# Second experts of a two-layer transformer block: transposition and logits of the next item issued behind the down group

### What does this kernel compute?

```python
def _moe_layer(x, rw, rb, g, b, w1, b1, w2, b2):
    logits = jnp.einsum('bsh,he->bse', x, rw) + rb
    probs = jax.nn.softmax(logits, axis=-1)
    vals, idx = jax.lax.top_k(probs, K)
    vals = vals / vals.sum(axis=-1, keepdims=True)
    mu = x.mean(axis=-1, keepdims=True)
    xc = x - mu
    xhat = xc * jax.lax.rsqrt((xc * xc).mean(axis=-1, keepdims=True) + EPS)
    xe = xhat[None] * g[:, None, None, :] + b[:, None, None, :]
    h = jax.nn.gelu(jnp.einsum('ebsh,ehf->ebsf', xe, w1) + b1[:, None, None, :], approximate=False)
    y = jnp.einsum('ebsf,efh->ebsh', h, w2) + b2[:, None, None, :]
    expert_out = x[None] + y
    comb = jnp.einsum('bsk,bske->bse', vals, jax.nn.one_hot(idx, E, dtype=x.dtype))
    return jnp.einsum('bse,ebsh->bsh', comb, expert_out)
x = hidden_states
for l in range(L):
    x = _moe_layer(x, router_w[l], router_b[l], ln_g[l], ln_b[l], w1[l], b1[l], w2[l], b2[l])
```

### What does the change do?

In the loop over the steps from the fifth on, TensorE's instructions for the down group of the step before now stand ahead of the transposition and of the logits of the next item.

```diff
         for g in range(E1, NG):
             i, e = g // E1, g % E1
             more = i + 1 < ITEMS
             e1.pe_up(pe, g)
+            if g > E1:
+                e1.pe_down(pe, g - 1)
             if more and e == 2:
                 e1.pe_turn(pe, i + 1)
             if more and e == 3:
                 e1.pe_logits(pe, i + 1)
-            if g > E1:
-                e1.pe_down(pe, g - 1)
         e1.pe_down(pe, NG - 1)
```

### What did one profiled run look like?

The page is one execution under the profiler, slowest core; times in us unless marked ns, Lnnn a source line. Parts: engine busy times, 40 slices in busy tenths (PEclk is TensorE's granted clock), DMA queues, the critical chain, the costliest instruction groups (busy, mean ns, idle before and its releaser), DMA issues.

```text
span 240.8 us, 5323 instructions; the slowest of 8 cores (236.9 to 240.8 us)
## 1 busy us (share of the span) xinstructions
PE 221.3 (92%) x1873; PEld 192.2 (80%) x1873; DVE 164.9 (68%) x649; ACT 113.5 (47%) x319; POOL 73.4 (30%) x115
## 2 busy tenths in 40 slices
PE   8998988897989977999999999969879999999994
PEld 7987946563876576999999978758778999998994
DVE  2387576469746699558787775975368678767874
ACT  6422243359414762112134845954643555654562
POOL 4577323004311524003102230434015325432540
PEclk9999999999999999999999999985999999999999
DMA  6879999401700099992000040000000000000000
GB/s 159 177 182 201 201 291 337 157 1 28 251 0 1 5 321 302 308 343 122 1 3 0 4 173 3 3 0 0 3 0 1 3 1 3 0 1 3 0 14 11
DMA packets 8361, 21.75 MB, mean 90 GB/s; under 512 B 1712, under 2 KB 6064, under 8 KB 7568
## 3 DMA queue, kind: packets, MB, share of 16 engines
q1 hardware_dynamic: 7616, 20.50, 29.4%
q10 hardware_dynamic: 720, 0.92, 1.7%
HBM read 18.41 MB, written 0.13 MB: 77 GB/s over the span
## 4 chain that ended last, share of the span: by engine, by line
PE 63%; DVE 25%; issue 6%; ACT 3%; POOL 1%; DVEq 0%
PE bank L821 8%; PE bank L1324 7%; PE bank L592 7%; PE bank L1298 5%; PE bank L454 4%; PE bank L608 4%; PE bank L853 3%; PE bank L138 3%; PE bank L499 3%; PE bank L727 2%; PE bank L564 2%; DVE scores L1352 2%; PE bank L1099 2%; DVE logits_probs L1015 2%; DVE scores L1340 2%
## 5 line engine op out<-in xcount | busy, mean ns | idle before, releaser
L1308 ACT ACTIVATE scores<-bank,pars 128x128 f32<-128x128 f32 x128 | 36.5, 369 | 30.5 <-PE bank L1298 30.5
L1324 PE MATMUL bank<-e_w,scores 128*128 128x128 f32 x256 | 34.4, 278 | 1.8 <-DVE scores L1352 1.5
L1298 PE MATMUL bank<-scores,e_w 128*128 128x128 f32 x256 | 34.1, 277 | 0.0
L1324 PEld LDWEIGHTS bank<-e_w,scores 128*128 128x128 f32 x256 | 31.0, 192 | 2.4 <-issue 1.8
L1298 PEld LDWEIGHTS bank<-scores,e_w 128*128 128x128 f32 x256 | 31.3, 193 | 0.4 <-POOL scores L1252 0.2
L821 PE MATMUL bank<-qk,e_w 128*128 128x128 f32 (+1 forms) x192 | 26.0, 278 | 0.0
L821 PEld LDWEIGHTS bank<-qk,e_w 128*128 128x128 f32 (+1 forms) x192 | 22.9, 182 | 0.7 <-issue 0.3
L592 PE MATMUL bank<-e_w,mlp_w 128*128 128x256 f32 (+4 forms) x88 | 20.7, 357 | 2.9 <-DVE e_w L579 1.5
L830 ACT ACTIVATE rope_parts<-bank 128x256 f32<-128x256 f32 (+1 forms) x24 | 9.1, 380 | 26.9 <-PE bank L821 22.2
L574 ACT ACTIVATE e_w<-bank 64x256 f32<-64x256 f32 (+4 forms) x22 | 7.4, 337 | 28.2 <-PE bank L564 28.2
L592 PEld LDWEIGHTS bank<-e_w,mlp_w 128*128 128x128 f32 x88 | 14.1, 189 | 8.0 <-ACT e_w L574 5.4
(11 more groups left out here) (177 smaller groups left out, 450.0 us busy)
## 6 DMA issues: line engine op xcount, KB each, us to landing
e_w<-in_e_w SPq DMA_DIRECT2D x4, 2048.0 KB, 20.0
e_w<-in_e_w SPq DMA_DIRECT2D x4, 960.0 KB, 12.0
e_w<-kerple_shifted SPq DMA_DIRECT2D x2, 1024.0 KB, 12.4
a_w<-in_a_w SPq DMA_DIRECT2D x1, 1041.0 KB, 8.4
e_w<-in_w_qk SPq DMA_DIRECT2D x4, 256.0 KB, 6.6
e_w<-in_b_rows SPq DMA_DIRECT2D x1, 1024.0 KB, 6.0
e_w<-kerple_shifted SPq DMA_DIRECT2D x2, 256.0 KB, 4.6
w_v_o<-in_w_v SPq DMA_DIRECT2D x1, 512.0 KB, 15.4
```

Source lines behind the costliest of these rows:

```text
L1298: mm = pe.matmul(self.h_ps[g % self.UPS][:, P * fc:P * fc + P], self.w[:, i // HALVES, e, P * fc:P * fc + P], self.xe[:, g % self.XS, :], ...
L1308: op = act.activation(self.hid[:, g % self.HS, fc, :], self.h_ps[g % self.UPS][:, P * fc:P * fc + P], ACT.Gelu, bias=self.par(i // HALVES, ...
L1324: mm = pe.matmul(self.y_ps[g % 2][:, 0:P], self.hid[:, g % self.HS, fc, :], self.w[:, i // HALVES, e, F1 + P * fc:F1 + P * fc + P], start= ...
```

### What were the times without the change?

| | |
|---|---|
| time, median of 3 | 241.03 us (240.85 to 242.58) |
| the profiled execution's own time | 242.65 us |
| its span, slowest core | 240.8 us (cores: 236.9 to 240.8) |
| granted TensorE clock of the cores | 0.983 to 0.993 |
| busy: TensorE, VectorE, ScalarE, GpSimd | 92%, 68%, 47%, 30% |
| up products L1298 | 34.1 us, 256 of them |
| down products L1324 | 34.4 us, 256 of them |
| transposition L1246 | 8 of them, six in the loop of the change |

### What was expected?

The prediction took TensorE to bound the loop over the second experts, idle only before each transposition. Six waits of 0.35 us give 2.1 us; 241.0 less 2.1 is 238.9 us, range 238.0 to 240.5.

### Faster or slower?

The edit saved 0.57% of the run time.

The changed kernel takes 241.06 us (median of 20, 239.84 to 243.15), the kernel before 242.42 us beside it (median of 20, 240.85 to 243.14). The ratio is 0.9943, with a 95% interval of 0.9921 to 0.9966: faster, by 1.4 us. Of the 22 executions of the changed kernel 10 count as slow, as the cores of the first die took over 1% longer than those of the second at a lower clock; the other 12, with the profiled one among them, have a median of 240.66 us, and the ratios further down leave out executions of 260 us and more.

The account below looks back on a forecast made before the run.

Parts of the forecast that it names:

- the base of 241.0 us: Whole kernel before the change: its time taken as 241.0 us, from which the expected gain was subtracted.
- the clock of the loop: Granted clock in the loop over the second experts; the prediction did not mention it and gave it no term.
- The most likely class: Whole kernel: a time within 1% of the kernel before, given a chance of 0.58.
- TensorE sets the pace: Loop over the second experts: items repeat in 7.90 us, with TensorE idle in one place, losing 0.35 us before the transposition.
- VectorE keeps up: Weighting-to-normalisation chain, 4.6 us: starts 0.35 us earlier, transposition gets 0.9 us room; later scaling falls within 1.27 us idle.
- The term of six times 0.35 us: Loop over the second experts: covering TensorE's wait at six transpositions, 0.35 us each, was to save 2.1 us.
- moving the logits only shifts 0.14 us: TensorE in the loop: the logits' 0.14 us merely go behind the down group, with no gain or loss.

### Why was the prediction only partly right?

The main cause of the measured outcome: the change removes a wait of TensorE and shortens the loop over the second experts by 2.7 us at full clock (53.72 to 51.00 us on one core). But in the measurement that counts the granted clock fell to 0.81 for about 15 us of the loop on some cores. In the profiled execution these were two cores, whose loops took 53.45 and 53.47 us, and they were the slowest of the eight. Run again on two chips, numbered 14 and 7, where the profiled executions show no such fall, the same kernel took 239.7 us in both, against 242.4 and 242.9 us of the kernel before (ratios 0.9905 and 0.9880). In the measurement that counts it took 241.06 against 242.42 us, so 1.4 of the 2.7 us were left.

Two steps failed together: the base of 241.0 us, which was 1.4 us too low, and the clock of the loop, which was silently taken to stay at 1.00; its fall cost about 1.4 us (241.06 against 239.7 us). The gain, foretold as 2.1 us and in truth 2.7 us, made up for 0.6 us of it: 238.9 and 1.4 and 1.4 less 0.6 give the measured 241.1 us. Either error alone would have left the time inside the range. The most likely class, a change within 1%, came in (ratio 0.9943), but by luck: the working had no fall of the clock in it, and without one the same kernel gained 1.0 to 1.2%.

- That TensorE sets the pace, and waits in each item only for the transposition's input, was right. With the wait filled by two useless products ahead of the transposition the kernel took the same time (ratio 0.9987), and with the transposition alone moved behind the down group an item took 7.55 us where it had taken 7.90 us.
- That VectorE keeps up was right. VectorE scales and copies the transposed rows later than before, and the weighting of the step after still waits for TensorE, now for 0.49 us where it had 1.27 us (changed kernel, core 4):

```profile
209.88 0.35 DVE L1352 SCALAR_TENSOR_TENSOR scores<-bank,r_comb,scores 128x128 f32<-128x128 f32 x1 [0.49 <-PE bank L1324]
```

- The term of six times 0.35 us, 2.1 us, was too small: the loop lost 2.7 us. A usual item went from 7.89 to 7.48 us, 0.41 us: 0.35 us of wait, and 0.06 us since a transposition that need not wait holds up the next group for 0.11 us and not 0.17 us. One item had also taken 8.23 us in the kernel before (core 4). There VectorE pauses for 0.46 us ahead of the routing values, for a reason that was not found, and with VectorE on the chain this pause reached TensorE. It is still there in the changed kernel:

```profile
210.88 0.22 DVE L1285 SCALAR_TENSOR_TENSOR r_values<-bank,e_sigma,e_shift 128x4 f32<-128x4 f32 x1 [0.46 <-DVE e_shift L1281]
```

  but that item now takes 7.56 us: VectorE's slack takes the pause up. The prediction multiplied the gap of one item and did not add up all six.
- That moving the logits only shifts 0.14 us was wrong in part. With only the transposition moved, the logits left ahead of the down group hold it up for 0.22 us, as they come close behind the copy that they read, and the item with VectorE's pause takes 7.85 us; the loop takes 51.73 us instead of 51.00 us. In the measured times the two orders could not be told apart (0.9907 and 0.9905 on one chip); in the median core they could (236.9 and 236.2 us).
- The first step that failed was unspoken: that the clock in the loop stays at 1.00, as in the profile of the kernel before. In the profiled execution of the changed kernel it did not on two of eight cores. That it did not in the others either is inferred: in each of the 22 the first die had at least one core with a mean clock under 0.976, 57 of 176 cores in all, against none of 80 when the same kernel ran again on chips 14 and 7. What set it off stays open. The packed instruction stream with real weights is not enough, as all 16 cores profiled there ran the loop at 1.00 with TensorE busy for 44.75 us or more of the 45 from 185 to 230 us, and filling the wait in the old order changed nothing on chip 15. The chip alone is not shown either: its number is not on record, and beside it the 20 times of the kernel before, 240.85 to 243.14 us, look like those elsewhere. By this argument that kernel mostly kept its clock, but of its clocks only one execution is recorded. A joint condition, a chip near its limit and a loop without pauses, would fit both; it is argued, not shown. Whether zero weights would keep the clock up where it falls was not tested, as it did not fall again.
- The starting point was the other step that failed. 241.03 us, the median of three, came from a pair of clusters: of twenty times of the kernel before six lie at 240.9 to 241.2 us and fourteen at 242.2 to 243.1 us. The two differ by whether some core enters the loop late. Of the executions of that kernel beside the other runs, whose cores are all on record, the nine at 240.9 to 241.5 us have no core over 239.7 us, and the 34 at 242.1 to 243.8 us have at least one of 240.2 us or more. The profile before has both kinds of core, here core 0 (first) and core 2:

```profile
160.00:170.00 10.00, 8.40 (x91) 7.26 (x92) 6.56 (x30) 6.54 (x19) 2.83 (x5) 1.00 0.01 2
```
```profile
160.00:170.00 10.00, 9.63 (x69) 7.98 (x69) 5.91 (x32) 5.79 (x14) 2.83 (x5) 0.66 0.00 0
```

  In the stage ahead of the loop core 2's clock is at half (1.2 GHz) for most of the stretch (mean 0.66), and it enters the loop at 181.92 us, core 0 at 178.02 us. Of these 3.9 us 1.4 us were there before, as the transposition L1246 ahead of this stage starts at 160.17 us and at 158.78 us; the other 2.5 us come in the stretch at half clock. Core 6, with a mean of 0.70, loses 2.8 us there, but reached the stage at 158.05 us and enters at 180.12 us. So it takes a late arrival and the half clock together. 242.42 us less the 2.1 us foretold would have been 240.3 us.

### What carries over to other kernels?

When an in-order engine waits for one late input while other work of its own is ready, put the ready work ahead; the gain here was the wait itself, plus an irregular delay of the producer that the new slack took up, so add up the waits of all repeats and don't multiply one. Before trusting a gain in a loop that leaves TensorE no pause, look at the granted clock of every core in that loop, on more than one chip: here a fall to 0.81 ate half of it. And with a time that is that of the slowest of eight cores, look how the times cluster before a median of three becomes the base of a forecast.

### What did the runs show of the hardware?

- A third clock level, 0.81, for about 15 us on two of the four cores of a die, which ended with TensorE as busy as before. Groups of four products (eight records) went from 1.06 to 1.24 us. The same program ran the loop at 1.00 on all 16 cores profiled in two later measurements.
- Zero weights changed neither the loop's schedule nor, at clock 1.00, its time: ratio 0.9991 for the kernel before.
- A stretch at half clock ahead of the loop (mean 0.66 to 0.70 over 10 us) cost a core about 2.5 to 2.8 us; which cores have one changes from execution to execution.
